# Attention with a mixture of experts on one core: input load, value load, key and query reads, layer offset and batch statistics move to other slots of a chunk

**Profiler page.** One profiled execution on the slowest core, in us unless ns is written; L12 is line 12 of the kernel. 1 busy time (PEld: TensorE's weight loads), 2 busy tenths in 40 slices (PEclk: granted clock), 3 DMA queues, 4 the chain that ended last, 5 costly groups with the idle time before them and its releaser, 6 DMA issues.

```text
span 1183.6 us, 26492 instructions
## 1 busy us (share of the span) xinstructions
PE 1016.0 (86%) x7939; PEld 789.9 (67%) x7939; DVE 719.8 (61%) x2383; ACT 688.6 (58%) x1715; POOL 716.0 (60%) x991
## 2 busy tenths in 40 slices
PE   4388798898989988989889899992489999999967
PEld 2366576676666766767667677771379988888942
DVE  3356576776676767757767677762645555555525
ACT  3167575676766766767767677772235555555510
POOL 9125376686766866767768677777335555555530
PEclk9589898999988989989999999996689999999989
DMA  3779765747567466475674675511532222222238
GB/s 88 163 166 243 159 126 138 142 129 146 122 152 145 121 120 148 135 152 110 158 149 126 121 151 151 90 37 36 183 99 66 68 71 65 69 69 65 62 127 322
DMA packets 334587, 147.72 MB, mean 125 GB/s; under 512 B 212650, under 2 KB 298228, under 8 KB 334484
## 3 DMA queue, kind: packets, MB, share of 16 engines
q1 hardware_dynamic: 323284, 124.24, 46.7%
q0 software_dynamic: 8704, 17.97, 4.5%
q10 hardware_dynamic: 2496, 4.23, 0.9%
HBM read 81.06 MB, written 65.26 MB: 124 GB/s over the span
## 4 chain that ended last, share of the span: by engine, by line
POOL 39%; issue 30%; DMA 12%; PE 8%; DVE 4%; SPq 3%; ACT 1%; DVEq 1%; POOLq 1%; ACTq 0%
POOL x_expert L724 10%; DMA y_token<-y_out,dest 7%; POOL probs L704 7%; POOL probs L702 5%; POOL o_tmp L734 2%; POOL rstd L638 2%; POOL h2f L769 2%; POOL h_rows L750 2%; POOL x_res L773 2%; POOL h2f L746 2%; PE pO L1567 2%; DMA fin_y<-y_token 2%; POOL h2f L764 2%; POOL y_token L786 1%; ACT y_out L1313 1%
## 5 line engine op out<-in xcount | busy, mean ns | idle before, releaser
L786 POOL DMA_INDIRECT y_token<-y_out,dest x144 | 155.1, 1077 | 146.3 <-issue 78.5
L993 DVE TENSOR_REDUCE row_max<-pS1a 128x2 f32<-128x512 f32 x256 | 174.7, 682 | 69.3 <-PE pS1a L1402 68.7
L702 POOL TENSOR_SCALAR_AFFINE_SELECT probs<-probs 128x512 f32<-128x512 f32 x128 | 92.7, 724 | 203.4 <-ACT probs L1233 202.2
L993 DVE TENSOR_REDUCE row_max<-pS1b 128x2 f32<-128x512 f32 x256 | 174.1, 680 | 47.7 <-PE pS1b L1402 46.8
L1399 PE MATMUL pS1a<-k_diag,q_pack 128*128 128x256 f32 x512 | 135.7, 348 | 62.5 <-DVE row_max L993 45.0
L1233 ACT ACTIVATE probs<-pS2a 128x512 f32<-128x512 f32 x256 | 153.4, 599 | 54.9 <-PE pS2a L1414 50.4
L1233 ACT ACTIVATE probs<-pS2b 128x512 f32<-128x512 f32 x256 | 155.0, 606 | 30.5 <-PE pS2b L1414 30.2
L1399 PEld LDWEIGHTS pS1a<-k_diag,q_pack 128*128 128x128 f32 x512 | 82.4, 200 | 115.6 <-DVE row_max L993 59.4
L724 POOL DMA_INDIRECT x_expert<-h_rows,row_i x128 | 131.7, 1029 | 35.5 <-issue 35.5
L1567 PEld LDWEIGHTS pO<-w_ring,hidT 128*128 128x128 f32 x1152 | 138.8, 195 | 19.0 <-issue 17.7
L1567 PE MATMUL pO<-w_ring,hidT 128*128 128x128 f32 x1152 | 146.5, 281 | 4.9 <-DVE y_sum L1149 4.9
(11 more groups left out here) (219 smaller groups left out, 2169.4 us busy)
## 6 DMA issues: line engine op xcount, KB each, us to landing
images<-high SPq DMA_DIRECT2D x64, 256.0 KB, 2.3
k_diag<-images SPq DMA_DIRECT2D x64, 192.0 KB
q_pack<-images SPq DMA_DIRECT2D x64, 192.0 KB
xs<-x_expert SPq DMA_DIRECT2D x72, 130.0 KB, 2.4
flats<-flat SPq DMA_DIRECT2D x32, 256.0 KB, 6.2
compact<-flats SPq DMA_DIRECT2D x128, 64.0 KB, 2.8
images<-low SPq DMA_DIRECT2D x32, 256.0 KB, 2.1
fin_y<-y_token SPq DMA_DIRECT2D x16, 512.0 KB, 5.5
```

Source lines behind the costliest of these rows:

```text
L702: pool.affine_select(out=pr[:, :, P:2 * P], in_=pr[:, :, P:2 * P], compare_op=ALU.is_ge, fill=0.0, base=0, pattern=[[0, HG], [-1, P]], cha ...
L786: pool.indirect_dma_start(y_token[:, :], bass.IndirectOffsetOnAxis(ap=dest[:, (u - 1) % SU, k:k + 1], axis=0), y_out[:, (u - 1) % 2, k, :] ...
L993: dve.tensor_reduce(row_max[:, g % 2, h, :], pS1[h % 2][:, :].rearrange("p (k j) -> p k j", k=NBLK), AX_X, ALU.max).then_inc(s_red, 1)
```

**Starting point.**

| | before |
|---|---|
| time, median of 3 runs (lowest to highest) | 1180.42 us (1175.41 to 1184.22) |
| profiled execution, its own time / span | 1185.57 us / 1183.6 us |
| PE busy | 1016.0 us (86%) |
| PE weight loads, VectorE, ScalarE, GpSimd | 67%, 61%, 58%, 60% |
| queue q1 (the hardware queue of the bulk loads and stores) | 323284 packets, 124.24 MB, 46.7% of 16 engines' span |
| DMA of the span | 147.72 MB, 334587 packets, 212650 of them under 512 B |

**Computes.**

```python
# x: 32 x 256 x 128 float32; 16 heads of 8; 8 experts, top 2
h = layernorm(x) * (1 + ca) + sa            # ca, sa, ga ... : modulation rows, one set for each batch
q, k, v = h @ Wq.T + bq, h @ Wk.T + bk, h @ Wv.T + bv     # viewed as (batch, head, 256, 8)
qk = einsum('bhid,bhjd->bhij', q, k)
scores = where(mask, qk, 0.0) * scale       # mask: i - 128 <= j < i + 128
x = x + ga * (softmax(scores) @ v)
h = layernorm(x) * (1 + cb) + sb
gate = softmax(h @ w_gate.T); cw = its two largest for each token
y = sum over the chosen experts of cw * (gelu(h @ W1 + b1) @ W2 + b2)
out = x + gb * y
```

**Patch.** The change alters order alone. SyncE loads the input of chunk T+3 in slot 1 where it did so in slot 4, the values of chunk T+1 in slot 3 (before: slot 4, behind the keys), and the queries directly behind the keys in slot 4 (before: slot 5); the store of a finished batch moves from j = 1 to j = 2. On VectorE the layer offset moves from between the first two maxima of slot 0 to behind the shift row that ends the slot, the batch statistics from ahead of the fourth maxima of j = 1 to behind that slot's shift row, and the batch mean from the end of j = 1 to j = 2. ScalarE normalises the first three tiles of chunk T+2 in slots 1 to 3, where it did so in slots 0 to 2; the fourth stays in slot 4.

```diff
--- before.py
+++ after.py
@@ -526,6 +526,8 @@
                 farther = live(T + 3, CHUNKS)
                 if isinstance(it, int) and it == 0 and 6 <= g < 6 + NE:
                     late_load(g - 6)
+                if farther and s == 1:
+                    load_x_at(T + 3, 1 - par)
                 if first and s == 0:
                     store_v(1)
                 if first and s == 1:
@@ -534,16 +536,14 @@
                     read_compact(T + 1, 1)
                 if soon and s == 2:
                     write_image(T + 1, 0)
+                if soon and s == 3:
+                    load_v(T + 1, 1 - par)
                 if soon and s == 4:
                     write_image(T + 1, 1)
                     read_keys(T + 1, 1 - par)
-                    load_v(T + 1, 1 - par)
-                if soon and s == 5:
                     read_queries(T + 1, 1 - par)
                 if ahead and s == 5:
                     store_v(T + 2)
-                if farther and s == 4:
-                    load_x_at(T + 3, 1 - par)
                 if ahead and s == 6:
                     write_flat(T + 2, 0)
                 if ahead and s == 7:
@@ -551,6 +551,9 @@
                     read_compact(T + 2, 0)
                 if g % GB == 2 and live(GB * it + g // GB - 2, NB):
                     B = GB * it + g // GB - 2
+                    apart(sp, s_fin, B + 1)
+                    sp.dma_start(rows_of(x_mid_tok, B).rearrange("b p k e -> p (b k) e"),
+                                 x_new[:, B_par(g), :, :]).then_inc(s_st[B_par(g)], 16)
                     apart(sp, s_h2, B)
                     sp.dma_start(cs_all[:, :, :], rows_of(mod_rows, B)[:, 3:5, :].broadcast_to([P, 2, E])).then_inc(s_cs, 16)
                 if g % GB == 1:
@@ -563,10 +566,6 @@
                                      rows_of(x_tok, B - 1).rearrange("b p k e -> p (b k) e")).then_inc(s_xr[q], 16)
                         sp.dma_start(ga_all[:, q, :],
                                      rows_of(mod_rows, B - 1)[:, 2, :].to_broadcast([P, E])).then_inc(s_xr[q], 16)
-                    if live(B - 2, NB):
-                        apart(sp, s_fin, B - 1)
-                        sp.dma_start(rows_of(x_mid_tok, B - 2).rearrange("b p k e -> p (b k) e"),
-                                     x_new[:, B_par(g), :, :]).then_inc(s_st[B_par(g)], 16)
 
             def B_par(g):
                 return (g // GB) % 2
@@ -999,6 +998,8 @@
 
                 if live(G, GROUPS):
                     maxima(0)
+                if j == 2 and live(B - 2, NB):
+                    batch_mean(B - 2)
                 if j == 2 and live(B - 3, NB):
                     take_logits(B - 3)
                     largest(B - 3)
@@ -1009,8 +1010,6 @@
                     gates(B - 4, b)
                 if j == 3 and live(B - 2, NB):
                     batch_offset(B - 2)
-                if ahead and not first and s == 0:
-                    layer_offset(T + 2)
                 if live(G, GROUPS):
                     maxima(1)
                 if j == 0 and live(B - 1, NB):
@@ -1030,8 +1029,6 @@
                 if j == 3 and live(B - 3, NB):
                     rows_f(B - 3)
                     gate_inverse(B - 3)
-                if j == 1 and live(B - 2, NB):
-                    batch_stats(B - 2, b)
                 if j == 0 and live(B - 2, NB):
                     dve.wait_ge(s_f2, B - 1)
                     dve.reciprocal(rden[:, b, :, :].rearrange("p k h -> p (k h)"),
@@ -1049,8 +1046,8 @@
                     values(1, pS2[0])
                     layer_stats(2, 0, 1)
                     layer_mean(2)
-                if first and s == 1:
-                    layer_offset(2)
+                if ahead and s == (1 if first else 0):
+                    layer_offset(T + 2)
                 if soon and s in (1, 3):
                     remainder(T + 1, s // 2)
                 if ahead and s == 4:
@@ -1060,7 +1057,7 @@
                 if farther and s == 6:
                     layer_mean(T + 3)
                 if j == 1 and live(B - 2, NB):
-                    batch_mean(B - 2)
+                    batch_stats(B - 2, b)
 
             over_groups(dve, slot)
 
@@ -1281,9 +1278,9 @@
                     exponentials(3)
                 if first and s == 2:
                     normalise(2, 0, [0, 1])
-                if ahead and not first and s in (0, 1):
-                    normalise(T + 2, par, [s])
-                if ahead and s == 2:
+                if ahead and not first and s in (1, 2):
+                    normalise(T + 2, par, [s - 1])
+                if ahead and s == 3:
                     normalise(T + 2, par, [2])
                 if live(G - 3, GROUPS):
                     act.wait_ge(s_pv, G - 2)
```

**Forecast.** TensorE was taken to set the attention's pace, losing time to VectorE. Stops 39, clock 22, layer offset 10 and batch statistics 4 us make 75, less 4 given back: 1180 - 71 = 1109 us, between 1085 and 1145.

**After the run.** Faster: a run takes 5.0% less time than it did.

The changed kernel took 1122.32 us (median; 1115.38 to 1128.55), the kernel before, measured with it, 1181.55 us. The ratio is 0.9504, with a 95% interval of 0.9436 to 0.9572: some 59 us faster. The profiled execution took 1128.55 us, with a span of 1126.6 us, and all of its gain lies in the attention. The last value product starts at 745.6 us, where it started at 803.2 us, 57.6 us sooner. From there to the first second-layer matmul of an expert it is 46.4 us (792.0 us), and it was 47.3 us (850.5 us).

What follows compares the result with a forecast made beforehand.

Steps and rivals of the forecast that it cites:

- the load's own term: Attention, input loaded in slot 1: TensorE's stops vanish in 13 chunks, 39 us, and 22 us of clock come back.
- The clock comes back: TensorE's granted clock in the attention: 26 us of full clock missing over 640 us, 22 of them counted as regained.
- The step of the layer offset and the batch statistics: VectorE's moves in the attention: 10 us from the layer offset over 13 chunks, perhaps 4 us from the batch statistics.
- What was put down against the change: SyncE's new load order and less time for flatten and compact transfers in shorter chunks: 4 us given back.
- The feared case: Keys and queries, issued behind the values, late for each chunk's first slot, say 7 us in 15 chunks: about 1210 us.
- transfers that keep their slack: Case in the attention where no transfer becomes a new wait: the time comes out near 1095 us.

**Why the forecast held, and where its terms were off.**

The forecast was 1109 us, between 1085 and 1145; the kernel took 1122.32 us, where it had taken 1181.55 us. The gain came for the main reason that was given, the input load. It was some 12 us smaller than the sum had it, above all because the load's own term was 16 us too large.

**The main cause.** The input of chunk T+3 was issued behind the value load, and VectorE, which works in program order, stood for it until it landed: 3.7 us a chunk in the ten chunks between 200 and 700 us. TensorE then stood 3.0 us a chunk for the maxima behind, and after eight of these ten stops it ran at a granted clock of 0.50, its 1.2 GHz level. Issued in slot 1, the load lands long before its statistics are due (one is issued at 279.39 us, and its statistics start at 306.26 us). With the load alone moved the kernel took 1139.8 us where the kernel before took 1184.81 us: 45 of the 59 us. With everything in the change except the load it took 1239.18 us, as VectorE's wait grew from 37.3 to 77.7 us per 500 us. With no DMA moved and only the statistics taken a slot later it took 1161.59 us, 23 us less, which shows that the wait by itself costs time. The other half of the 45 us came only with the load itself moved out from behind the values.

The Trainium skill states, on the page "DMA: Bandwidth & Descriptors", section "Queues, rings and completion order", that the DMAs of one issuing engine share one row of rings, and that each DMA engine takes the descriptors of a ring in order. The traces agree: issued behind values, images, keys and queries, in the kernel with everything but the load moved, the input let VectorE on some 9 us after its issue at 338.79 us, and issued in slot 1 of the changed kernel it landed 3.2 us after its issue (median).

**The clock comes back.** The forecast counted on it, and it did: 0.96 before and 1.00 after, between 200 and 700 us. It is 1.00 with the load alone too, and 0.92 with everything but the load. No run changes the clock and leaves the stops, but windows over the same ten chunks give an estimate; first the kernel before, then the one with the load alone moved (length, busy time of TensorE and the other engines, granted clock, DMA share, GB/s):

```profile
218.80:694.30 475.50, 429.81 (x3746) 323.15 (x3748) 333.32 (x1081) 330.08 (x801) 335.61 (x501) 0.96 0.63 137
```

```profile
211.40:650.20 438.80, 417.07 (x3747) 314.68 (x3748) 335.82 (x1081) 327.52 (x802) 333.15 (x501) 1.00 0.68 148
```

For the same number of matmuls TensorE is busy 12.7 us less and idle 24.0 us less. Of the 3.7 us that such a chunk gains, some 1.3 us are then faster matmuls and 2.4 us shorter stops. The ends of matmuls are modelled, so this split is rough.

**The term of the input was too large.** The forecast had 39 us for the stops and 22 us for the clock, 61 us in 13 equal chunks or 3.0 and 1.7 us in each; the load alone gave 45 us. By the estimate above both shares were too large: 2.4 us a chunk for the stops and 1.3 us for the clock. The stops behind the input went whole, but new ones came. The compact transfers, a step of the keys and queries on their way through DRAM and later in the same queue, became the next late ones. ScalarE waited for them 23.9 us between 200 and 700 us, where it had waited 0.5 us, and TensorE stood 6.2 us behind ScalarE, where the kernel before shows no such wait. And the chunks are not equal: with the load alone, the first two distances between chunks (from one value issue to the next) gained 1.4 and 2.1 us, where the ten from the fourth on gained 3.7 us each. In these first chunks the expert weights stand in the same queue. With those weights loaded one expert a chunk the changed kernel took 1110.17 us, 12 us less, and the first two distances fell from 47.47 and 50.29 us to 42.75 and 42.97 us.

**The step of the layer offset and the batch statistics failed as it was argued.** The forecast gave them 14 us, on the ground that VectorE stood 1.27 us a chunk for GpSimd, and TensorE 1.23 us behind it, and that this wait would leave the path of the scores. Moved alone, with the norms, they gave nothing: 1185.37 us against 1184.81 us. TensorE's wait of 12.3 us for the second maxima became one of 12.4 us for the shift row, because VectorE's reciprocal waits for the same late GpSimd a few steps on. The wait had changed its place and its name, not its length. In that kernel the input's stop was still there, and TensorE's part of it grew from 30.1 to 34.0 us per 500 us, which may have hidden a gain. On top of all of SyncE's moves, the moves on VectorE and ScalarE may be worth some 10 us (from 0.9585 to 0.9504 of the kernel before, and from 43.34 to 42.56 us a steady chunk), though TensorE still stands 1 us a chunk for the shift row. The intervals of the two ratios overlap, and why the moves would pay only there stays open. That 10 us lie near the 14 us of the forecast doesn't bear out its argument.

**What was put down against the change came in part.** The forecast took off 4 us for the new order of values and queries and for flatten and compact transfers with less time. The order cost nothing that can be seen: against the kernel with only the load moved, the other moves of SyncE took ScalarE's wait for the compact transfers from 23.9 to 15.6 us, and the time from 0.9623 to 0.9585 of the kernel before, again with intervals that overlap. The late compact transfers did come, but in the changed kernel little of them reaches TensorE: ScalarE waits 14.1 us between 200 and 700 us, and TensorE 1.1 us behind it. The feared case, keys and queries late in each chunk, is not seen in the steady chunks; one stop of 4.32 us at the first score of a chunk, which waits for both, stands near 140 us, among the expert weights, and the slow start went when those were spread. The 1095 us that the forecast named for transfers that keep their slack do not come out of its own sum: 1180 - 75 is 1105 us.

The forecast range, 60 us wide, held with the main cause right, its size 16 us too large, and one step (14 us) wrong as it was argued. By the medians, with the parts added in this order, the load gave 45 us, SyncE's other moves some 4 us and the moves on VectorE and ScalarE some 10 us, against 61 us, a loss of 4 us and 14 us in the forecast; so the errors cancel in part, and that the time came within 1.2% of the forecast is in part luck.

**What to carry to other kernels.**

A load that is issued behind a long transfer in one queue can be late by what stands ahead of it; issue what is due early ahead of the long transfers, and look at the consumer's wait for it, not at the DMA's mean share, which was 0.62 before and 0.66 after. When such a wait goes, the next transfer in the same queue can become the late one, so read its slack before the whole gain is counted, and count the chunks in which other traffic shares the queue apart from the steady ones. A wait for a late engine that is moved behind one instruction is met at the next instruction that needs the same engine: follow the late engine, not the name of the wait.

**What the runs showed of the hardware that was not expected.**

The same 256 KB load of the input took very different times by its place in the queue: it landed 3.2 us after the issue (median) in the changed kernel, and let VectorE on some 9 us after it when issued behind values, images, keys and queries. SyncE's issue of the values, which held it for 7.33 us at the busy place, took 3.89 us a slot earlier with the same bytes.

The clock did not fall after every stop. In the kernel before, TensorE's ten stops behind the input between 200 and 700 us lasted from 2.32 to 3.95 us. After the two shortest (2.32 and 2.35 us) the granted clock stayed at 1.00; after the other eight (2.78 to 3.95 us) it went down to 0.50 for some microseconds.
